# One 256 KB block per group of token tiles for x, normalised rows and result; twelve output adds inside the second FFN

## The chip, the cores and the metric

The kernel runs on one core of a Trainium2 chip. The metric is the device time in microseconds of one execution, as the median of several runs. Work is spread over TensorE (PE), VectorE (DVE), ScalarE (ACT), GpSimd (POOL) and the queues from which DMAs are issued: SyncE's (SP), ScalarE's (ACTq) and GpSimd's (POOLq). One engine's instructions run in the order in which they are written; engines wait for each other by semaphores.

## The reference

Input x has 4 sequences of 512 tokens with 128 features, 2048 tokens in all. Three residual steps follow each other, each on a normalised copy of x:

```python
x = x + 0.5 * ffn(layernorm(x))     # top-1 mixture of 8 experts, 128 -> 512 -> 128
x = x + attn(layernorm(x))          # q * ema_scan(v), normalised, gated, projected
x = x + 0.5 * ffn(layernorm(x))     # the same experts and router again

def ffn(x):
    probs = softmax(x @ w_router); sel = argmax(probs); wgt = max(probs)
    for e in range(8):
        y = relu(x @ w1[e] + b1[e]) @ w2[e] + b2[e]
        out += (sel == e) * wgt * y
```

## The kernel before

A token tile is 128 tokens, one on each partition; there are NT = 16 of them, in NG = 4 groups of TG = 4 (one group is one sequence). In SBUF, `XIO[:, t, :]` holds x of tile t and later the result, `XN` the normalised rows, `X` the running sum.

Each FFN runs sparsely. Routing gives every token a slot; slots come in NJ = 23 tiles of 128, and one slot tile belongs to one expert. The normalised rows are stored to DRAM (`xn_rows`, 4 DMAs of 256 KB, `store_xn`), and POOL gathers the 128 rows of each slot tile back into `xg` (line 308, 23 indirect DMAs; an empty slot gives row 0). PE transposes a tile (`turn`, line 505), multiplies by W1 (`up`, 513) and by W2 (`down`, 523); ACT applies the relu (396); DVE copies the transposed tile (840), copies the expert's W1 into a ring (850), and adds the bias (`finish`, 855). SP stores each finished tile to `y_rows` (252), and POOL gathers the rows of each token tile back into `yg` (`gather_back`, 317). Token tile t waits there until slot tiles up to t + 7 have landed in DRAM. DVE then adds `yg`, weighted, to the running sum.

In the second FFN the last DIRECT = 3 slot tiles (20 to 22) are not gathered for token tiles 13 to 15: PE multiplies them by weight matrices (`near_rows`, 540) and DVE adds these (`add_near`, 915); the other tokens of these three token tiles come by a gather as before, in which every slot beyond tile 19 is clamped to one and the same row (line 819), and their add takes weight 0 for it (`far_w`, 896).

The order around the change is written out by hand. In the second FFN, DVE's `tile(1, j)` does `fetch_x(j + 2)`, `fetch_w1(j + 3)` and `finish(j)`, and the table `done` says which token tiles are added to the result after it (`combine_out`, 881). ACT issues two of the six stores of the result, behind `hidden(1, 21)` and `hidden(1, 22)`; SP issues four, behind the last `y_rows` store. Each store waits until DVE has counted its adds in `add_sb`. At the start, SP issues all loads: constants, x in three DMAs (group 0, group 1, groups 2 and 3 together), then HALF, W1, W2, B2. In DRAM, x, `xn_rows` and the result lie as `(p t) h`: row 16p + t, so one partition's 16 rows stand together (8 KB), and a DMA of one group takes 2 KB from each 8 KB.

Of the kernel before, what the change touches and what calls it, by code (L numbers as in the profile page):

```python
# [13 lines left out]
P = 128  # L14
H = 128
T = 2048
NT = T // P
SEQ = 512
NG = T // SEQ
TG = SEQ // P  # L20
# [11 lines left out]
T_DIRECT = NT - DIRECT  # L32
# [14 lines left out]
D_TRI, D_SHARE, D_ONES, D_MASK, D_TOK = 0, 128, 256, 384, 384 + E * NR  # L47
# [8 lines left out]
def program(nc, x, w1, b2, w2, attn, const, half, out):  # L56
    with ExitStack() as ctx:
        def sb(name, shape, dt=F32):
            return ctx.enter_context(nc.sbuf_tensor(name, shape, dt))
# [4 lines left out]
        def sem(name):  # L64
            return ctx.enter_context(nc.semaphore(name))

        def sems(name, n):
            return [sem(f"{name}{i}") for i in range(n)]

        xn_dram = [nc.dram_tensor(f"xn_rows{k}", [T, H], F32, kind="Internal").ap() for k in range(2)]  # L70
        y_dram = [nc.dram_tensor(f"y_rows{k}", [NJ * P, H], F32, kind="Internal").ap() for k in range(2)]

        xn_rows = [d.rearrange("(p t) h -> p t h", p=P) for d in xn_dram]
        x_rows = x.rearrange("(p t) h -> p t h", p=P)
        out_rows = out.rearrange("(p t) h -> p t h", p=P)


        X = sb("X", [P, NT, HX])
# [1 line left out]
        XIO = sb("XIO", [P, NT, H])  # L80
# [119 lines left out]
        x_in = sems("x_in", 3)  # L200
# [23 lines left out]
        add_sb, out_st = sem("add_sb"), sem("out_st")  # L224
# [13 lines left out]

        @block.sync
        def _(sp):  # L240
            def load_x(g0, g1, sem_):
                c = slice(g0 * TG, g1 * TG)
                sp.dma_start(XIO[:, c, :], x_rows[:, c, :]).then_inc(sem_, 16)

            def store_xn(g):
                sp.wait_ge(xn_sb[1], g + 1)
                sp.dma_start(xn_rows[1][:, g * TG:(g + 1) * TG, :],
                             XN[:, g * TG:(g + 1) * TG, :]).then_inc(xn_out[1], 16)

            def store_y(k, j):  # L250
                sp.wait_ge(y_sb[k], j + 1)
                sp.dma_start(y_dram[k][j * P:(j + 1) * P, :], ys[:, j, :]).then_inc(y_out[j], 16)

            def store_out(t0, t1):
                sp.wait_ge(add_sb, t1)
                sp.dma_start(out_rows[:, t0:t1, :], XIO[:, t0:t1, :]).then_inc(out_st, 16)

            sp.dma_start(CST[:, :], const).then_inc(cst_in, 16)

            load_x(0, 1, x_in[0])  # L260
            load_x(1, 2, x_in[1])
            load_x(2, NG, x_in[2])
            sp.dma_start(HALF[:, :], half).then_inc(half_in, 16)
            sp.dma_start(W1[:, :, :], w1.rearrange("e p n -> p e n")).then_inc(w1_in, 16)
            sp.dma_start(W2[:, :, :], w2.rearrange("e p n -> p e n")).then_inc(w2_in, 16)
            sp.dma_start(B2[:, :, :].rearrange("p e n -> p (e n)"), b2.partition_broadcast(P)).then_inc(b2_in, 16)

            for j in range(NJ):
                store_y(0, j)

            for g in range(NG):
                store_xn(g)

            for j in range(NEAR):
                store_y(1, j)
            store_out(8, 12)
            store_out(12, 14)
            store_out(14, NT - 1)
            store_out(NT - 1, NT)
            sp.wait_ge(out_st, 16 * 6)  # L280
# [64 lines left out]
        def _(act):  # L345
            def store_xn(g):
                act.wait_ge(xn_sb[0], g + 1)
                act.dma_start(xn_rows[0][:, g * TG:(g + 1) * TG, :],
                              XN[:, g * TG:(g + 1) * TG, :]).then_inc(xn_out[0], 16)

            def store_out(t0, t1):
                act.wait_ge(add_sb, t1)
                act.dma_start(out_rows[:, t0:t1, :], XIO[:, t0:t1, :]).then_inc(out_st, 16)

            def evacuate(n, g, bank_):
                act.wait_ge(xt_ps[n], g + 1)
# [35 lines left out]
            def hidden(k, j):  # L392
                u = j % 2
                act.wait_ge(h_ps[k], j + 1)
                for c in range(FC):
                    nc.scalar.activation(hid[:, u, c * P:(c + 1) * P], psH[u][:, c * P:(c + 1) * P], ACT.Relu,  # L396
                                         bias=w1c[:, j % RING, F + c:F + c + 1]).then_inc(h_sb[k], 1)
# [16 lines left out]
            for g in range(NG):  # L414
                normalise(0, g)
                store_xn(g)
# [34 lines left out]
            for j in range(NJ):  # L451
                hidden(1, j)
                if j == 12:
                    act.wait_ge(direct_ps, 1)
                    nc.scalar.copy(by_lane[:, 0:3, :].rearrange("p n l -> p (n l)"), psD[:, 0:3 * P]
                                   ).then_inc(by_lane_sb, 1)
                if j == 14:
                    act.wait_ge(direct_ps, 2)
                    nc.scalar.copy(by_lane[:, 3:6, :].rearrange("p n l -> p (n l)"), psQ[:, 0:3 * P]
                                   ).then_inc(by_lane_sb, 1)  # L460
                if j == 21:
                    store_out(0, 4)
            store_out(4, 8)

        @block.tensor
        def _(pe):
# [187 lines left out]
                turn_x(XIO, g, first_bank(g), xt_ps[0])  # L654
            pe.wait_ge(idle_sb, 2)
            pe.wait_ge(rw_sb, 1)
            pe.wait_ge(x_in[2], 16)
            for g in range(2, NG):
                turn_x(XIO, g, first_bank(g), xt_ps[0])
                route(g - 2)  # L660
# [51 lines left out]
        def _(dve):  # L712
# [23 lines left out]
            def ln_stats(n, g):  # L736
                dve.wait_ge(order, ln_sums(X if n else XIO, g))
                ln_aggr(n, g)
# [152 lines left out]
            def combine_out(t):  # L891
                if t < T_DIRECT:
                    combine(1, t).then_inc(add_sb, 1)
                else:
                    dve.wait_ge(yg_in[t], 32)
                    v.scalar_tensor_tensor(XIO[:, t, :], yg[:, t, :], far_w[:, t - T_DIRECT:t - T_DIRECT + 1],
                                           X[:, t, 0:H], ALU.mult, ALU.add).then_inc(add_sb, 1)
# [87 lines left out]
            ln_stats(0, 0)  # L985
            dve.wait_ge(x_in[1], 16)
            ln_stats(0, 1)
            dve.wait_ge(x_in[2], 16)
            ln_stats(0, 2)
            dve.wait_ge(cst_in, 16)  # L990
            choose_first(0)
# [63 lines left out]
            routing(1, chosen)  # L1055
            start_ffn(1)

            done = {16: (0, 1), 17: (1, 2), 18: (2, 3), 19: (3, 4), 20: (4, 6), 21: (6, 8), 22: (8, 10)}
            for j in range(NJ):
                tile(1, j)  # L1060
                if j == 3:
# [2 lines left out]
                    weights_by_token(j - 4)  # L1064
                for t in range(*done.get(j, (0, 0))):
                    combine_out(t)
            for t in range(10, T_DIRECT):
                combine_out(t)
            for t in range(T_DIRECT, NT):
                added = add_near(t)  # L1070
# [50 lines left out]
```

## Time and profile before

| | us |
|---|---|
| median of 3 runs (lowest, highest) | 179.62 (179.59, 180.12) |
| the profiled execution's own time | 179.33 |
| its span in the profile | 177.5 |
| PE busy | 161.3 (91%) |
| DVE busy | 111.8 (63%) |
| POOL busy | 97.4 (55%) |
| ACT busy | 90.0 (51%) |
| granted clock of PE, mean | 0.988 |

The span is the time from the first to the last event of the profile; 1.8 us of the execution lie around it. A busy share is a mean over stages; which engine or transfer ends last in a stage is read from the chain of waits.

### The profile page before, as it was taken

The page shows a single profiled execution, that of the slowest core. Times are in us where ns is not written, and L with a number is a line of the kernel's source. Part 1 is how long each engine was busy: PE and PEld are TensorE (multiplying, and loading weights), DVE is VectorE, ACT ScalarE, POOL GpSimd, SP SyncE. Part 2 cuts the span into 40 slices and gives each one's busy share as a digit, 9 for nine tenths or more (in the row PEclk, how much of TensorE's full clock was granted, in tenths as well). Part 3 has the DMA queues.
Part 4 walks back from the last instruction along what each step waited for, and adds up shares of the span by engine and source line. Part 5 has one row for each costly group of instructions (what it writes and reads, how often), then busy time and mean ns, then how long its engine had stood idle before and what let it go on. Part 6 is the DMA issues. An engine that isn't in the chain of part 4 may idle for free.

```text
span 177.5 us, 4080 instructions
## 1 busy us (share of the span) xinstructions
PE 161.3 (91%) x1183; PEld 133.9 (75%) x1183; DVE 111.8 (63%) x434; ACT 90.0 (51%) x276; POOL 97.4 (55%) x117
## 2 busy tenths in 40 slices
PE   7597998999999799999999998998999999999930
PEld 3495444999999699956867784454899999999920
DVE  1637975445654388678798997985447654455460
ACT  3238522665665556863626453860665665566500
POOL 5250217777777758573334060507777777765640
PEclk9999999999999999999999999999999999999995
DMA  4999941232368622320000011031223349532471
GB/s 98 302 402 409 350 136 44 64 86 78 92 76 61 118 79 57 89 64 15 15 0 4 0 59 61 6 118 43 60 80 86 84 76 69 116 92 78 119 183 40
DMA packets 13812, 17.80 MB, mean 100 GB/s; under 512 B 2304, under 2 KB 8448, under 8 KB 13792
## 3 DMA queue, kind: packets, MB, share of 16 engines
q1 hardware_dynamic: 10288, 10.52, 17.6%
q0 software_dynamic: 2496, 5.12, 17.4%
q10 hardware_dynamic: 1008, 1.90, 3.2%
q8 instruction: 11, 0.18, 0.4%
q14 instruction: 9, 0.07, 0.2%
HBM read 11.57 MB, written 5.96 MB: 99 GB/s over the span
## 4 chain that ended last, share of the span: by engine, by line
PE 54%; DVE 15%; DMA 14%; POOL 7%; issue 6%; SPq 1%; POOLq 1%; ACT 0%; DVEq 0%
PE psH L513 16%; PE psY L523 14%; DMA yg<-y_rows,slot_row 5%; POOL xg L308 5%; DMA XIO<-x 4%; PE psH L608 3%; DMA xg<-xn_rows,row_of_slot 3%; PE psT L505 2%; PE psV L574 2%; PE psD L591 2%; DMA y_rows<-ys 2%; POOL yg L317 2%; PE psD L480 2%; PE psQ L574 2%; DVE lane_oh L812 2%
## 5 line engine op out<-in xcount | busy, mean ns | idle before, releaser
L396 ACT ACTIVATE hid<-psH,w1c 128x128 f32<-128x128 f32 x184 | 52.5, 368 | 41.9 <-PE psH L513 41.0
L308 POOL DMA_INDIRECT xg<-xn_rows,row_of_slot x46 | 44.8, 974 | 24.3 <-issue 12.8
L513 PE MATMUL psH<-xgt,w1c 128*128 128x128 f32 x368 | 49.0, 276 | 0.1
L523 PE MATMUL psY<-W,hid 128*128 x352 | 46.7, 276 | 0.0
L513 PEld LDWEIGHTS psH<-xgt,w1c 128*128 128x128 f32 x368 | 44.8, 192 | 1.0 <-DVE w1c L850 0.5
L523 PEld LDWEIGHTS psY<-W,hid 128*128 128x128 f32 x352 | 42.8, 192 | 0.1
L317 POOL DMA_INDIRECT yg<-y_rows,slot_row x32 | 30.6, 958 | 13.4 <-DMA y_rows<-ys 7.1
L850 DVE COPY w1c<-W 128x516 f32 x46 | 20.8, 451 | 18.5 <-issue 6.4
L855 DVE TENSOR_TENSOR ys<-psY,B 128x128 f32<-128x128 f32 x44 | 12.8, 290 | 21.6 <-PE psY L523 18.9
L293 POOL TENSOR_TENSOR rstd<-vare,neg_half 128x4 f32<-128x4 f32 x12 | 12.5, 1038 | 23.7 <-DVE vare L745 23.5
L469 PE MATMUL psH<-idle 128*128 128x512 f16 x84 | 18.9, 380 | 0.0
L505 PE MATMUL psT<-CST,xg 128*128 128x128 f32 x46 | 12.8, 278 | 3.0 <-DVE xgt L840 1.5
L469 PEld LDWEIGHTS psH<-idle 128*128 128x128 f16 x84 | 8.2, 99 | 9.2
L840 DVE COPY xgt<-psT 128x128 f32<-128x128 f32 x46 | 13.0, 283 | 2.9 <-PE psT L505 2.7
L387 ACT ACTIVATE XN<-X,nmr,rstd 128x128 f32<-128x128 f32 x32 | 13.2, 485 | 1.3 <-POOL nmr L295 1.2
L505 PEld LDWEIGHTS psT<-CST,xg 128*128 128x128 f32 x46 | 6.7, 145 | 5.2 <-issue 4.1
L301 POOL TENSOR_TENSOR rstd_y<-vary,neg_half 128x4 f32<-128x4 f32 x4 | 4.1, 1016 | 10.5 <-DVE vary L945 10.5
L469 PE MATMUL psV<-idle 128*128 128x512 f16 x21 | 7.2, 461 | 1.2 <-DVE idle L977 1.2
L387 ACT ACTIVATE XN<-XIO,nmr,rstd 128x128 f32<-128x128 f32 x16 | 6.6, 483 | 2.4 <-POOL nmr L295 1.5
L404 ACT ACTIVATE gate<-psG 128x512 f32<-128x512 f32 x4 | 2.4, 597 | 9.3 <-PE psG L574 9.3
L357 ACT COPY XT<-psT 128x512 f32<-128x512 f32 x4 | 2.3, 585 | 8.3 <-PE psT L473 8.3
L881 DVE SCALAR_TENSOR_TENSOR X<-yg,half_w,XIO 128x128 f32<-128x128 f32 x16 | 5.2, 342 | 1.7 <-DMA yg<-y_rows,slot_row 1.7
(169 smaller groups left out, 198.6 us busy)
## 6 DMA issues: line engine op xcount, KB each, us to landing
y_rows<-ys SPq DMA_DIRECT2D x43, 64.0 KB, 1.7
W<-w SPq DMA_DIRECT2D x1, 2064.0 KB, 11.2
W<-w SPq DMA_DIRECT2D x1, 2048.0 KB, 16.4
xn_rows<-XN ACTq DMA_DIRECT2D x4, 256.0 KB, 5.0
xn_rows<-XN SPq DMA_DIRECT2D x4, 256.0 KB, 2.4
xg<-xn_rows,row_of_slot POOLq DMA_INDIRECT x46, 2.8
XIO<-x SPq DMA_DIRECT2D x2, 256.0 KB, 4.9
XIO<-x SPq DMA_DIRECT2D x1, 512.0 KB, 6.4
```

Source lines behind the costliest of these rows:

```text
L293: nc.gpsimd.tensor_tensor(rstd[:, c], vare[:, c], neg_half[:, :], ALU.pow).then_inc(pow_sb, 1)
L308: pool.indirect_dma_start(out=xg[:, j, :], out_offset=None, in_=xn_dram[k], in_offset=bass.IndirectOffsetOnAxis(ap=row_of_slot[:, j:j + 1] ...
L317: pool.indirect_dma_start(out=yg[:, t, :], out_offset=None, in_=y_dram[k][0:ready * P, :], in_offset=bass.IndirectOffsetOnAxis(ap=slot_row ...
L387: last = nc.scalar.activation(XN[:, t, :], source[:, t, 0:H], ACT.Identity, scale=rstd[:, t:t + 1], bias=nmr[:, t:t + 1])
L396: nc.scalar.activation(hid[:, u, c * P:(c + 1) * P], psH[u][:, c * P:(c + 1) * P], ACT.Relu, bias=w1c[:, j % RING, F + c:F + c + 1]).then_ ...
L469: nc.tensor.matmul(bank_[:, :], idle[:, 0:P], idle[:, :], start=True, stop=True)
L505: nc.tensor.transpose(psT[:, 0:P], xg[:, j, :], ident).then_inc(xg_ps[k], 1)
L513: last = nc.tensor.matmul(psH[j % 2][:, c * P:(c + 1) * P], w1c[:, j % RING, c * P:(c + 1) * P], xgt[:, j % HRING, :], start=True, stop=True)
L523: last = nc.tensor.matmul(y_bank(j)[:, 0:H], hid[:, j % 2, c * P:(c + 1) * P], W2[:, bass.ds(e, 1), c * H:(c + 1) * H].rearrange("p e n -> ...
L840: v.tensor_copy(xgt[:, j % HRING, :], psT[:, 0:P]).then_inc(xg_sb[k], 1)
L850: v.tensor_copy(w1c[:, j % RING, :], W1[:, e, :].rearrange("p e n -> p (e n)")).then_inc(w1_sb[k], 1)
L855: v.tensor_tensor(ys[:, j, :], y_bank(j)[:, 0:H], B2[:, e, :].rearrange("p e n -> p (e n)"), ALU.add).then_inc(y_sb[k], 1)
```

## The change

x, `xn_rows` and the result lie as `(g p i) h` in DRAM: group g is one block of 256 KB, in which partition p has 4 rows (2 KB) one behind the other. The table of row numbers (`D_TOK`) and the host's reshapes follow. x is loaded in four DMAs of 256 KB; the last two count on one semaphore, which its two users now wait on for 32. In the second FFN the adds of token tiles 0 to 11 stand behind slot tiles 15 to 21, where those of 0 to 9 stood behind 16 to 22. ACT's two stores stand one slot tile earlier.

```diff
-        xn_rows = [d.rearrange("(p t) h -> p t h", p=P) for d in xn_dram]
-        x_rows = x.rearrange("(p t) h -> p t h", p=P)
-        out_rows = out.rearrange("(p t) h -> p t h", p=P)
+        group_rows = "(g p i) h -> p g i h"
+        xn_rows = [d.rearrange(group_rows, g=NG, p=P) for d in xn_dram]
+        x_rows = x.rearrange(group_rows, g=NG, p=P)
+        out_rows = out.rearrange(group_rows, g=NG, p=P)
...
-            def load_x(g0, g1, sem_):
-                c = slice(g0 * TG, g1 * TG)
-                sp.dma_start(XIO[:, c, :], x_rows[:, c, :]).then_inc(sem_, 16)
+            def load_x(g, sem_):
+                sp.dma_start(XIO[:, g * TG:(g + 1) * TG, :], x_rows[:, g, :, :]).then_inc(sem_, 16)
...
-                sp.dma_start(out_rows[:, t0:t1, :], XIO[:, t0:t1, :]).then_inc(out_st, 16)
+                sp.dma_start(out_rows[:, t0 // TG, t0 % TG:t0 % TG + t1 - t0, :], XIO[:, t0:t1, :]).then_inc(out_st, 16)
...
-            load_x(0, 1, x_in[0])
-            load_x(1, 2, x_in[1])
-            load_x(2, NG, x_in[2])
+            for g in range(NG):
+                load_x(g, x_in[min(g, 2)])
...
+                if j == 20:
+                    store_out(0, 4)
                 if j == 21:
-                    store_out(0, 4)
-            store_out(4, 8)
+                    store_out(4, 8)
...
-            pe.wait_ge(x_in[2], 16)
+            pe.wait_ge(x_in[2], 32)
...
-            done = {16: (0, 1), 17: (1, 2), 18: (2, 3), 19: (3, 4), 20: (4, 6), 21: (6, 8), 22: (8, 10)}
+            done = {15: (0, 1), 16: (1, 3), 17: (3, 4), 18: (4, 6), 19: (6, 8), 20: (8, 10), 21: (10, 12)}
...
-            for t in range(10, T_DIRECT):
+            for t in range(12, T_DIRECT):
                 combine_out(t)
...
-    half[:, D_TOK:D_TOK + NT] = NT * np.arange(P)[:, None] + np.arange(NT)
+    half[:, D_TOK:D_TOK + NT] = TG * np.arange(P)[:, None] + SEQ * (np.arange(NT) // TG) + np.arange(NT) % TG
```

On DVE, the last slot tiles of the second FFN and what follows them, before (`ys` is a `finish`, 881 an output add, 915 `add_near`, 896 the adds of token tiles 13 to 15):

```order
L881 SCALAR_TENSOR_TENSOR XIO<-yg,half_w,X 128x128 x2
L855 ISA
L855 TENSOR_TENSOR ys<-psY,B2 128x128
L881 SCALAR_TENSOR_TENSOR XIO<-yg,half_w,X 128x128 x2
L855 ISA
L855 TENSOR_TENSOR ys<-psT,B2 128x128
L881 SCALAR_TENSOR_TENSOR XIO<-yg,half_w,X 128x128 x5
L915 TENSOR_TENSOR X<-X,psD 128x128
L915 TENSOR_TENSOR X<-X,psQ 128x128
L915 TENSOR_TENSOR X<-X,psG 128x128
L896 SCALAR_TENSOR_TENSOR XIO<-yg,far_w,X 128x128 x3
```

and the same stretch now (the line numbers are one higher):

```order
L882 SCALAR_TENSOR_TENSOR XIO<-yg,half_w,X 128x128 x2
L856 ISA
L856 TENSOR_TENSOR ys<-psY,B2 128x128
L882 SCALAR_TENSOR_TENSOR XIO<-yg,half_w,X 128x128 x2
L856 ISA
L856 TENSOR_TENSOR ys<-psT,B2 128x128
L882 SCALAR_TENSOR_TENSOR XIO<-yg,half_w,X 128x128
L916 TENSOR_TENSOR X<-X,psD 128x128
L916 TENSOR_TENSOR X<-X,psQ 128x128
L916 TENSOR_TENSOR X<-X,psG 128x128
L897 SCALAR_TENSOR_TENSOR XIO<-yg,far_w,X 128x128 x3
```

Behind the last `finish` one output add is left of five; the four others moved in between the `finish` of slot tiles 15 to 21.

On ACT, the end of the second FFN before (`hid` is the relu, four to a slot tile):

```order
L459 COPY by_lane<-psQ 128x384
L396 ACTIVATE hid<-psH,w1c 128x128 x28
L353 DMA out<-XIO 128x512
L396 ACTIVATE hid<-psH,w1c 128x128 x4
L353 DMA out<-XIO 128x512
L57 UNCONDITIONAL_BRANCH
```

and now:

```order
L459 COPY by_lane<-psQ 128x384
L396 ACTIVATE hid<-psH,w1c 128x128 x24
L353 DMA out<-XIO 128x512
L396 ACTIVATE hid<-psH,w1c 128x128 x4
L353 DMA out<-XIO 128x512
L396 ACTIVATE hid<-psH,w1c 128x128 x4
L57 UNCONDITIONAL_BRANCH
```

Both stores of the result stand one slot tile (four relus) earlier, and the second one has a slot tile's relus behind it.

## Rows read from the trace of the kernel before

**Rows 1.** The page: busy time and share of each engine.

```profile
PE 161.3 (91%) x1183; PEld 133.9 (75%) x1183; DVE 111.8 (63%) x434; ACT 90.0 (51%) x276; POOL 97.4 (55%) x117
```

**Rows 2.** The chain of waits, 160 to 178: start us, us, what.

```profile
162.44 1.52 DMA y_rows<-ys
...
164.22 0.94 POOL yg L317
...
165.90 1.17 POOLq L57
...
169.87 4.00 DMA yg<-y_rows,slot_row
...
173.90 0.35 DVE XIO L896
```

**Rows 3.** DMA issues, whole run: count, KB each, median us from issue to landing.

```profile
y_rows<-ys SPq DMA_DIRECT2D x43, 64.0 KB, 1.7
...
yg<-y_rows,slot_row POOLq DMA_INDIRECT x32, 2.6
...
out<-XIO SPq DMA_DIRECT2D x2, 64.0 KB, 1.8
```

**Rows 4.** DMA issues from 168.5 to 169.

```profile
out<-XIO ACTq DMA_DIRECT2D x1, 256.0 KB, 2.7
yg<-y_rows,slot_row POOLq DMA_INDIRECT x1, 3.5
```

**Rows 5.** DMA issues from 170.2 to 170.6, the store among them.

```profile
out<-XIO SPq DMA_DIRECT2D x1, 256.0 KB, 2.7
```

**Rows 6.** DMA issues from 147 to 148.5: the last two gathers of normalised rows.

```profile
xg<-xn_rows,row_of_slot POOLq DMA_INDIRECT x2, 5.8
```

**Rows 7.** Timeline of DVE, 163 to 172: start, us, what, [idle before and its end].

```profile
163.38 0.43 DVE L850 COPY w1c<-W 128x516 f32 x1 [0.51 <-ACT hid L396]
...
164.01 0.29 DVE L855 TENSOR_TENSOR ys<-psY,B 128x128 f32<-128x128 f32 x1 [0.20 <-PE psY L523]
...
164.22 0.34 DVE L881 SCALAR_TENSOR_TENSOR XIO<-yg,half_w,X 128x128 f32<-128x128 f32 x1
...
167.91 0.61 DVE L881 SCALAR_TENSOR_TENSOR XIO<-yg,half_w,X 128x128 f32<-128x128 f32 x2
...
169.16 1.40 DVE L881 SCALAR_TENSOR_TENSOR XIO<-yg,half_w,X 128x128 f32<-128x128 f32 x5
...
171.19 0.35 DVE L896 SCALAR_TENSOR_TENSOR XIO<-yg,far_w,X 128x128 f32<-128x128 f32 x1
```

**Rows 8.** Timeline of ACT's queue and PE, 164 to 166.

```profile
164.92 0.34 ACTq L353 DMA_DIRECT2D out<-XIO  x1
...
165.60 1.06 PE L513 MATMUL psH<-xgt,w1c 128*128 128x128 f32 x8
```

**Rows 9.** Timeline of SP's queue at the start.

```profile
1.16 1.37 SPq L243 DMA_DIRECT2D XIO<-x  x3
...
3.05 0.43 SPq L264 DMA_DIRECT2D W<-w  x1
3.52 0.98 SPq L265 DMA_DIRECT2D W<-w  x1
```

**Rows 10.** Busy time by stretch, 2 to 8.5; the last number is GB/s.

```profile
2.00:3.50 1.50, 1.50 (x5) 0.67 (x4) 0.00 (x0) 0.21 (x2) 0.94 (x1) 1.00 0.80 242
3.50:5.50 2.00, 1.08 (x4) 0.49 (x3) 0.17 (x1) 0.00 (x0) 0.00 (x0) 1.00 0.68 96
5.50:8.50 3.00, 1.97 (x8) 1.57 (x8) 2.44 (x17) 1.11 (x2) 0.83 (x1) 1.00 0.96 347
```

**Rows 11.** The chain of waits, 0 to 10.

```profile
2.10 6.45 DMA XIO<-x
```

**Rows 12.** Timeline of DVE and PE, 60 to 62, in the first FFN.

```profile
60.74 0.35 DVE L881 SCALAR_TENSOR_TENSOR X<-yg,half_w,XIO 128x128 f32<-128x128 f32 x1 [1.73 <-DMA yg<-y_rows,slot_row]
...
61.75 0.30 PE L505 MATMUL psT<-CST,xg 128*128 128x128 f32 x1 [1.29 <-DVE xgt L840]
```

More of the change, by code:

```diff
@@ L240, in _ @@
         def _(sp):
-            def load_x(g0, g1, sem_):
-                c = slice(g0 * TG, g1 * TG)
-                sp.dma_start(XIO[:, c, :], x_rows[:, c, :]).then_inc(sem_, 16)
+            def load_x(g, sem_):
+                sp.dma_start(XIO[:, g * TG:(g + 1) * TG, :], x_rows[:, g, :, :]).then_inc(sem_, 16)
             def store_xn(g):
                 sp.wait_ge(xn_sb[1], g + 1)
-                sp.dma_start(xn_rows[1][:, g * TG:(g + 1) * TG, :],
+                sp.dma_start(xn_rows[1][:, g, :, :],
                              XN[:, g * TG:(g + 1) * TG, :]).then_inc(xn_out[1], 16)
@@ L347, in store_xn @@
                 act.wait_ge(xn_sb[0], g + 1)
-                act.dma_start(xn_rows[0][:, g * TG:(g + 1) * TG, :],
+                act.dma_start(xn_rows[0][:, g, :, :],
                               XN[:, g * TG:(g + 1) * TG, :]).then_inc(xn_out[0], 16)
@@ L352, in store_out @@
                 act.wait_ge(add_sb, t1)
-                act.dma_start(out_rows[:, t0:t1, :], XIO[:, t0:t1, :]).then_inc(out_st, 16)
+                act.dma_start(out_rows[:, t0 // TG, t0 % TG:t0 % TG + t1 - t0, :], XIO[:, t0:t1, :]).then_inc(out_st, 16)
             def evacuate(n, g, bank_):
@@ L987, in _ @@
             ln_stats(0, 1)
-            dve.wait_ge(x_in[2], 16)
+            dve.wait_ge(x_in[2], 32)
             ln_stats(0, 2)
@@ L1103 @@
     half[:, D_MASK:D_MASK + E * NR] = np.tile(np.arange(NR) > 0, E)
-    half[:, D_TOK:D_TOK + NT] = NT * np.arange(P)[:, None] + np.arange(NT)
+    half[:, D_TOK:D_TOK + NT] = TG * np.arange(P)[:, None] + SEQ * (np.arange(NT) // TG) + np.arange(NT) % TG
     arrays = {
-        "x": np.ascontiguousarray(a["L0_attn_x"].reshape(NT, P, H).transpose(1, 0, 2).reshape(T, H)),
+        "x": np.ascontiguousarray(a["L0_attn_x"].reshape(NG, TG, P, H).transpose(0, 2, 1, 3).reshape(T, H)),
         "w1": np.ascontiguousarray(np.concatenate([w1, b1], axis=2)),
@@ L1119 @@
     r = run_bass_kernel_spmd(nc, [arrays], core_ids=[0])
-    return r.results[0]["out"].reshape(P, NT, H).transpose(1, 0, 2).reshape(a["L0_attn_x"].shape)
+    return r.results[0]["out"].reshape(NG, P, TG, H).transpose(0, 2, 1, 3).reshape(a["L0_attn_x"].shape)
```

## The prediction, written before the changed kernel ran

> **What bounds the kernel now.** I read the busy shares first: PE 91%, DVE 63%, POOL 55% [rows 1]. These say that PE is the engine to feed, but not what ends the run, so I read the chain of waits next, at its two ends, where the change works. At the end PE is no longer on it. The reader is to see that the chain leaves PE and DVE with the store of a finished slot tile (162.44, 1.52 us), passes through POOL, which issues the last gathers one behind the other (164.22, a wait of its queue at 165.90), and ends in the gather of token tile 15: issued at 169.87, landed 4.00 us later. DVE's last add follows at 173.90 [rows 2]. After it come only its own 0.35 us, a 64 KB store (1.8 us to landing [rows 3]) and the end of the program. So the end is set by (a) when POOL issues the last gather and (b) how long that gather takes. DVE's adds are not on this path: it waits for the gathers.
>
> Third view, the DMA issues. A gather into `yg` takes 2.6 us from issue to landing in the median [rows 3]; that of token tile 14 took 3.5 [rows 4], that of tile 15 took 4.0 [rows 2]. Two things can lengthen them. First, stores of the result are in flight then: ACT's second one (256 KB) issued at about the same moment as the gather of tile 14 [rows 4], SP's first (256 KB) 0.4 us behind the gather of tile 15 [rows 5], and more behind it. Second, the rows: in tiles 14 and 15 many lanes are clamped to one and the same row (line 819). The last two gathers of normalised rows, whose empty slots all read row 0, took 5.8 us in the median with no result store in flight [rows 6]; so rows that repeat are slow by themselves, and no edit here touches that.
>
> At the start the chain is the load of x: the third x DMA, issued at 2.10, lands after 6.45 us, at 8.55 [rows 11], and all of PE's router work hangs on it. In the stretches the reader is to see a hole: 242 GB/s from 2 to 3.5, 96 from 3.5 to 5.5, 347 from 5.5 to 8.5 [rows 10]. Had the two middle microseconds moved data at 347, x would have landed 2.0 × (1 − 96/347) = 1.45 us earlier. SP issued W1 at 3.05 and W2 at 3.52 [rows 9], just ahead of the hole.
>
> **The change part by part.** *Output adds and stores.* The adds of tiles 0 to 11 now lie inside slot tiles 15 to 21. First, do they find their data? DVE reaches tile 11 as the second add behind slot tile 21, at 167.91 + 0.3 [rows 7]; its gather was issued at 164.22 [rows 2], plus the median 2.6 gives 166.8: 1.4 us to spare, the least of all twelve, as tile t needs slot tile t + 7 and the others stand further behind theirs. Second, do they delay DVE's own work in the tile? Slot tiles 15, 16, 18 and 19 get one add more. Two adds take 0.61 against 0.34 for one [rows 7], so 0.27 us each. Ahead of `finish(19)` DVE had only 0.20 us of idle time, because the last W1 copy stood 0.51 us idle before it [rows 7]; that half microsecond follows the copy of the transposed tile, and if it moves with it, `finish(19)` ends 0.27 − 0.20 = 0.07 us later. Its store is waited for by POOL's queue [rows 2], so this counts: bounds 0 (the idle time shrinks) to 0.27, I take 0.05. The last up-projection, at 165.60 [rows 8], needs the tile copied behind the adds of slot tile 19: these begin at 164.22 [rows 7], take 0.61, and the copy 0.28, so it has half a microsecond left. PE loses nothing.
>
> ACT's first store is issued behind the relu of slot tile 20, when tile 3 has long been added. The second takes the place of the first, at about 164.9 [rows 8], and needs tile 7, whose add ends at 164.22 + 0.61 = 164.83. The relus behind it wait for PE anyway. SP's first store waits for tile 11, now done at 167.91 + 0.61 = 168.52 and not behind the adds at 169.16 to 170.56 [rows 7]: it is issued near 168.6 and takes the place of the store that stood beside the gather of tile 14 [rows 4]. Thus tile 14's gather keeps one 256 KB store beside it, and tile 15's gather loses its own. SP's next store (128 KB) waits for tile 13's add, at 171.19 before [rows 7]. Four adds of those at 169.16 go, which would be 4 × 0.27 = 1.1 us; but `add_near` waits for PE and tile 12 for its gather, so I count half a microsecond: that store is issued near 171.1 and its data come when the last gather is under way.
>
> What is that worth? Below by nothing: 0, if the repeated row alone sets the 4.0 us. Above by 4.0 − 2.6 = 1.4, if the stores alone do. The nearest row is tile 14's gather, with repeated rows and one store beside it: 3.5. I take 4.0 − 3.5 = 0.5 us. As a bound on the store itself: 256 KB at 347 GB/s [rows 10] keep the 16 DMA engines busy for 0.76 us. The Trainium skill (DMA: Bandwidth & Descriptors, Queues, rings and completion order) says that each DMA engine takes its queues in turn, a whole packet at a time, so a gather's share on an engine would stand behind at most one packet of a store and not behind the store as a whole; the trace agrees in that the excess, 0.5, is below the 0.76 of a whole store.
>
> Against this stands what the earlier stores now meet: ACT's two are in flight while slot tiles 18 and 19 go to DRAM, which the chain waits for (1.52 us to landing in rows 2). Bounds 0 and two stores' time, 1.5 us; the second one's place (164.92) held a store of the same size before [rows 8] and the chain beside it was the one shown, so only the first is new. I take 0.05.
>
> *Layout.* Stores: 64 KB to `y_rows`, one block in DRAM, took 1.7 us, and 64 KB to the result, 512 B from every 8 KB, took 1.8 [rows 3]. So a block is worth 0.1 us at most on the last store; I take 0. The gathers read the same 512 B rows from other places: bounds ±0.1 on the first gather of each FFN, taken as 0. x: the last two groups come in two DMAs where they came in one, one more issue on SP, 1.37/3 = 0.46 us [rows 9], which also moves HALF, W1 and W2 back by that; none of these is waited for by then. Bounds for x: 0.46 later, if the issue counts; 1.45 earlier, if the 8 KB pitch makes the hole. I take 0: the stretch from 5.5 on moved x in the same layout at 347 GB/s [rows 10], so the pitch is not slow as such, and the queue is full when the fourth DMA joins it. The hole begins just behind the issue of W1, and would move with it. The Trainium skill (DMA: Bandwidth & Descriptors, Latency and other measured facts) has HBM reads slow down at row pitches of some MiB, not yet at 512 KiB, and advises contiguous blocks; by that too an 8 KB pitch costs nothing. The same page (Rules for kernel authors) would have few large transfers and not many small ones, which speaks against the split; by that the sum would be −0.4 + 0.46, about no change.
>
> *Sum.* −0.5 + 0.05 + 0.05 = −0.4 us, from the profiled execution's 179.33 to 178.9. That execution lies 0.3 us below the median of the runs, 179.62, so the forecast is 179.2.
>
> **The rivals.** *The pitch was the hole.* Then x lands 1.45 us earlier, PE starts as much earlier, and the whole chain behind it moves: −0.4 − 1.45, 177.8. For it: the hole is the one stretch in which x alone was read. Against it: 347 GB/s at the same pitch later, and W1's issue just ahead of it.
>
> *No gain at the end.* The repeated row sets the last gather, stores or not: 0 to +0.1, 179.7. For it: 5.8 us without any store [rows 6]. Against it: tile 15's gather against tile 14's. The same time results if the stores now collide with the gather in another way.
>
> *Slower: the earlier stores stand before the chain.* ACT's first store now lands on the stores of slot tiles 18 and 19 and the gathers behind them; each microsecond there passes through POOL to the last gather. With the two 256 KB stores in full (2 × 0.76), no gain at the end and the 0.1: 181.2; it decides from 0.5 us of delay on, 180.2. For it: the chain waits for exactly these DMAs. Against it: one store of two stood there before. What DVE waiting for a gather inside an FFN costs is seen in the first FFN (1.73 us of idle time, 1.29 for PE [rows 12]), but at slot tile 21 that would pass into the slack ahead of 173.90.
>
> **How the numbers follow.** Runs of this kernel tell about 0.3%, 0.54 us, from no change: faster means below 179.08, slower above 180.16. Forecast (0.5 ± 0.3 at the end, x where it was): 178.8 to 179.6, chance 0.55, of which 0.21 lies below 179.08. Pitch: 0.15, all faster. No gain: 0.20, of which 0.05 is faster through smaller gains of x or the gathers, and 0.01 slower. Slower rival, or x later by its 0.46 and more: 0.10. Together faster 0.41, same 0.48, slower 0.11. The range goes from the pitch rival's time, 177.8, to 180.0, in which the bounds of x's issue and of the first `finish` lie.
>
> **What would show it.** Right: the last gather takes about 3.5 us and DVE's last add comes about 3.5 us behind its issue, SP's first store is issued near 168.6, and x still lands near 8.5 with a hole that begins behind W1's issue. Wrong: the hole is gone (the pitch), the last gather takes 4.0 with no store beside it (the repeated row), or POOL issues the last gather later than 169.9 counted from the same start (the stores before the chain, or `finish(19)`).

## The result, and the profile after

The changed kernel took 177.71 us in the median of 20 runs (176.87 to 179.92), the kernel before 179.65 in 20 (178.63 to 181.02): ratio 0.9893, 95% interval 0.9867 to 0.9919. Faster by 1.1%, just below the predicted range (177.8 to 180.0). All ratios here leave out the slow executions of a kernel, those more than 1.5% above its fastest, so they can differ from the ratio of the medians. The profiled execution took 177.77 us, its span is 176.0 (before 179.33 and 177.5): 1.5 us less.

Line numbers after are one higher from line 243 on. I read the start first, as the pitch rival had to show there. The chain of waits of the changed kernel, 0 to 10 (start us, us, what):

```profile
2.58 4.97 DMA XIO<-x
7.54 0.14 issue
7.68 1.09 PE psH L474 x4
```

x has landed at 7.54, not 8.55 [rows 11]: 1.0 us sooner, although its last load was issued 0.48 later. The busy time by stretch (last number GB/s) shows where:

```profile
2.00:3.50 1.50, 1.50 (x5) 0.63 (x4) 0.00 (x0) 0.21 (x2) 0.94 (x1) 1.00 0.95 310
3.50:5.50 2.00, 1.25 (x8) 0.85 (x7) 1.33 (x9) 0.59 (x1) 0.00 (x0) 1.00 1.00 253
5.50:8.50 3.00, 1.48 (x8) 1.27 (x9) 2.34 (x16) 0.59 (x1) 1.77 (x3) 0.80 1.02 344
```

The hole of 96 GB/s [rows 10] is filled to 253, and the stretch ahead of it moves 310, not 242. POOL's first gather comes at 24.58, before at 26.04. That is 1.46 sooner; the 0.46 beyond x is PE. The timeline of PE before, then after (start, us, line, operation), the last transposes of x and the router's matmuls on them:

```profile
11.27 1.06 PE L473 MATMUL psY<-CST,XIO 128*128 128x128 f32 x4
12.12 1.32 PE L480 MATMUL psD<-router,XT 128*128 128x128 f32 x8
```

```profile
10.27 0.83 PE L474 MATMUL psY<-CST,XIO 128*128 128x128 f32 x4
10.93 1.06 PE L481 MATMUL psD<-router,XT 128*128 128x128 f32 x8
```

What comes ahead of these, from the landing of x on, takes the same in both (four transposes in 1.09, eight matmuls in 1.92 us); these two groups take 0.46 less. The granted clock after reads 0.50 from 8 to 10 (the lower level, 1.2 GHz), behind two waits of PE for x of 1.59 and 0.67 us, then 0.64 from 10 to 11 and 1.00 (2.4 GHz) from 11 on. Before, the column (third from the end in the lines below, first before, then after) reads 1.00 from 8 to 13, but equal work took as long as at 0.50 after, and these two groups longer; so by the durations PE was at the lower level there too, and left it later. The 0.46 is not all the change's: in a second trace of the changed kernel (e17 below) only 0.27 of it is there.

```profile
9.00:10.00 1.00, 1.00 (x7) 1.00 (x6) 0.97 (x8) 0.19 (x1) 0.90 (x1) 1.00 1.05 409
```

```profile
9.00:10.00 1.00, 1.00 (x6) 1.00 (x6) 0.32 (x4) 0.39 (x1) 0.77 (x2) 0.50 1.03 388
```

From there the lead is carried to the end: the first gather of the second FFN comes at 117.94 (before 119.65), the last gather of all at 168.34 (before 169.87). The chain after, 160 to 176:

```profile
160.82 1.88 DMA y_rows<-ys
...
162.97 1.07 POOL yg L317
...
164.36 1.17 POOLq L57
...
168.34 2.49 DMA yg<-y_rows,slot_row
...
170.86 0.35 DVE XIO L897
```

The last gather takes 2.49 us, not 4.00 [rows 2], so DVE's last add comes 3.0 us sooner, at 170.86 and not 173.90. But the span is only 1.5 us shorter. Half of that lead went nowhere; the end of the program tells where. These are rows of line 57, the program's end, on the queues (count, ns, first start us), before and then after:

```profile
L57 POOLq DRAIN  x1: 11392/11392/11392, 165.9 to 165.9; - x1
...
L57 SPq DRAIN  x1: 7/7/7, 176.1 to 176.1; - x1
```

```profile
L57 POOLq DRAIN  x1: 11365/11365/11365, 164.4 to 164.4; - x1
...
L57 SPq DRAIN  x1: 7/7/7, 173.0 to 173.0; - x1
```

POOL's DRAIN ends at 165.9 + 11.39 = 177.3 before and at 164.4 + 11.37 = 175.8 after, and the span 0.2 us later. SP, which waits for the stores of the result, was done at 176.1 before (1.2 us to spare) and at 173.0 after (2.8 to spare). The last waits of SP's queue, before and after, say the same (the profile names PE's queue as what ended them; they end where POOL's DRAIN ends):

```profile
SPq L57 <- PEq L57: 1.4, 1, 1.4
```

```profile
SPq L57 <- PEq L57: 2.9, 1, 2.9
```

This says that POOL sets the end; runs below test it. From the issue of the last gather to the end of the span it is 177.5 − 169.87 = 7.63 us before and 176.0 − 168.34 = 7.66 after, though one gather took 4.00 us and the other 2.49.

The adds and stores went as planned. Timeline of DVE after:

```profile
164.50 0.67 DVE L882 SCALAR_TENSOR_TENSOR XIO<-yg,half_w,X 128x128 f32<-128x128 f32 x2
...
166.29 0.60 DVE L882 SCALAR_TENSOR_TENSOR XIO<-yg,half_w,X 128x128 f32<-128x128 f32 x2
...
168.39 0.35 DVE L882 SCALAR_TENSOR_TENSOR XIO<-yg,half_w,X 128x128 f32<-128x128 f32 x1 [0.76 <-DMA yg<-y_rows,slot_row]
```

No add inside a slot tile waits for its gather; only tile 12's, behind the last one, does. And the stores (DMA issues 166.5 to 171.5; before, 256 KB took 2.7 [rows 4, 5]):

```profile
out<-XIO SPq DMA_DIRECT2D x1, 256.0 KB, 2.2
```

### The profile page after: what moved, and what is told of

Its sections match the earlier page's. It is cut to its first block, busy times and chain, and to the rows that moved or that the text cites. A ratio compares the mean times of both kernels' runs of the same rounds, so it can differ in the third digit from the quotient of the medians.

```text
span 176.0 us, 4081 instructions
## 1 busy us (share of the span) xinstructions
PE 159.8 (91%) x1183; PEld 132.7 (75%) x1183; DVE 111.9 (64%) x434; ACT 90.2 (51%) x276; POOL 97.9 (56%) x117
## 4 chain that ended last, share of the span: by engine, by line
PE 49%; DVE 15%; POOL 13%; DMA 10%; issue 8%; SPq 1%; POOLq 1%; ACT 0%; DVEq 0%
PE psH L514 13%; PE psY L524 12%; POOL xg L308 12%; DMA yg<-y_rows,slot_row 4%; PE psH L609 3%; DMA XIO<-x 3%; PE psV L575 2%; PE psD L592 2%; PE psT L506 2%; POOL yg L317 2%; PE psQ L575 2%; DVE lane_oh L813 2%; DMA xg<-xn_rows,row_of_slot 2%; PE psD L481 1%; PE psG L575 1%
```

## The experiments

Each ratio is to the kernel before on the same chip, with its 95% interval. Two theories stood at first. *Start*: x in blocks lands sooner, and the rest is worth nothing. *End*: earlier adds and stores shorten the last gather, and that is the gain.

**Which part carries it.** `e1_layout` is the changed kernel with adds and stores as before; `e2_schedule` has only these:

```diff
-            done = {16: (0, 1), 17: (1, 2), 18: (2, 3), 19: (3, 4), 20: (4, 6), 21: (6, 8), 22: (8, 10)}
+            done = {15: (0, 1), 16: (1, 3), 17: (3, 4), 18: (4, 6), 19: (6, 8), 20: (8, 10), 21: (10, 12)}
-                if j == 21:
+                if j == 20:
                     store_out(0, 4)
-            store_out(4, 8)
+                if j == 21:
+                    store_out(4, 8)
```

> The changed kernel with the adds and stores where they were before: only the layout in blocks and the four loads of x. Theory start (the gain comes from x landing earlier; the program's end waits for the DRAIN of POOL's queue, which ends 7.4 us behind the issue of the last gather, so that the landing of this gather counts for nothing): 177.7 us, as the changed kernel, x landing near 7.5, POOL's first gather about 1 to 1.5 us earlier than before. Theory end (the prediction's: the last gather lands sooner because fewer stores stand beside it): at most half of the gain, 179 or above.

> The kernel before with only the adds and stores of the changed one, old layout, three loads of x. Theory start: no change, 179.6, even if the last gather lands a microsecond sooner. Theory end: 178.5 to 179.1. If the last gather still takes 4.0 us here, the slow gathers of before came from the layout of the stores and not from when they were issued.

Measured: the layout alone 177.54, 0.9887 (0.9839 to 0.9936); the schedule alone 179.97, 1.0035 (0.9999 to 1.0071). The layout is all of the gain that can be told. In the schedule's trace the last gather did become short, and it brought nothing:

```profile
170.76 2.46 DMA yg<-y_rows,slot_row
```

```profile
L57 POOLq DRAIN  x1: 11352/11352/11352, 166.8 to 166.8; - x1
...
L57 SPq DRAIN  x1: 7/7/7, 175.5 to 175.5; - x1
```

POOL's DRAIN ends at 178.15, 2.6 us behind SP. The gather reads the same repeated rows as before, so the stores beside it made it long (4.00), not the rows. Their layout counts too: with the old schedule and the result in blocks the last gather took 3.15 (e1) and 3.08 us (e15 below).

The schedule also has a price, which the prediction's "slower" rival named. With two stores of the result in flight, the 64 KB store of slot tile 19 took 2.5 us here, before 1.5, and POOL, which waits for it ahead of the gather of token tile 12, issued this gather 0.9 later. Timeline of POOL, before and e2:

```profile
166.12 0.95 POOL L317 DMA_INDIRECT yg<-y_rows,slot_row  x1 [0.96 <-DMA y_rows<-ys]
```

```profile
167.02 0.94 POOL L317 DMA_INDIRECT yg<-y_rows,slot_row  x1 [1.64 <-DMA y_rows<-ys]
```

**Which part of the layout.** `e3_xblock`: x alone in blocks, three loads. `e4_four_loads`: four loads, x as before. `e12_xblock_four`: both. `e13_xnblock`: the normalised rows alone. `e14_pitch_8704`: x as before, but with a pitch of 17 rows (8704 B).

```diff
 e3, e12
-        x_rows = x.rearrange("(p t) h -> p t h", p=P)
+        x_rows = x.rearrange("(g p i) h -> p g i h", g=NG, p=P)
 e4, e12
-            load_x(2, NG, x_in[2])
+            load_x(2, 3, x_in[2])
+            load_x(3, NG, x_in[2])
 e13
-        xn_rows = [d.rearrange("(p t) h -> p t h", p=P) for d in xn_dram]
+        xn_rows = [d.rearrange("(g p i) h -> p g i h", g=NG, p=P) for d in xn_dram]
 e14 (x padded to 17 rows a partition)
-        x_rows = x.rearrange("(p t) h -> p t h", p=P)
+        x_rows = x.rearrange("(p t) h -> p t h", p=P)[:, 0:NT, :]
```

> The kernel before with x alone in blocks of 256 KB, still three loads (the third one of two blocks), everything else old. If the 8 KB pitch of x makes the hole between 3.5 and 5.5 us, the hole shrinks and x lands at 7.5 or earlier: 178.2 or below. If the split into four loads does it, x lands near 8.5 and the time is 179.6.

> The kernel before with x in four loads at the old pitch (2 KB out of every 8 KB), everything else old. The other half of the pair: if the split does it (the issue of W1 comes 0.46 us later), x lands near 7.5 and the time is near 178; if the pitch does, the hole stays, x lands at 8.5 to 9.0 and the time is 179.6 to 180.1.

> The kernel before with x in blocks and in four loads; xn_rows, the result and the schedule old. If x is the whole of the gain: 177.6, as the layout alone gave. If the layout of xn_rows or of the result carries part of it: 178.2, as x in blocks with three loads gave.

> The kernel before with only xn_rows in blocks. If the gathers' reads gain by it: 179.0 or below, the first gather of an FFN landing 0.3 us or more sooner than 2.6 to 2.8 us. If x is the whole of the gain: 179.5.

> The kernel before with x at a pitch of 17 rows instead of 16 (8704 bytes instead of 8192, one row unused); a load still takes 2 KB out of each pitch, from a stretch of 1 MB. If the hole comes from a pitch that is a power of two, it goes: 178.2 or below, as with x in blocks. If it comes from reading pieces spread over 1 MB, it stays: 179.5.

Measured: e3 178.2, 0.9945 (0.9912 to 0.9979); e4 180.0, 1.0027 (0.9991 to 1.0064); e12 178.55, 0.995 (0.9917 to 0.9983); e13 179.6, 1.0006 (0.9971 to 1.0041); e14 178.36, 0.998 (0.9943 to 1.0017). Blocks for x help, four loads without blocks and blocks for the normalised rows don't. The stretch from 3.5 to 5.5, with four loads at the old pitch, then in blocks:

```profile
3.50:5.50 2.00, 0.94 (x5) 0.54 (x4) 0.24 (x2) 0.00 (x0) 0.00 (x0) 1.00 0.67 165
```

```profile
3.50:5.50 2.00, 1.31 (x8) 0.91 (x7) 1.28 (x9) 0.58 (x1) 0.00 (x0) 1.00 0.99 258
```

The traces of all runs, those below too, agree: at the old pitch (before, e2, e4, e9, e13) x landed between 8.1 and 8.7, in blocks with four loads (eleven traces) between 6.9 and 7.9. e3's profiled execution, the slowest of its twelve, does not fit: 309 and 184 GB/s in the first two stretches, x landed at 8.23. That three loads in blocks land sooner is thus shown by no trace, only by the time.

With the pitch of 8704 B x landed at 7.82, as in blocks, and POOL's first gather came at 24.44 (302 and 201 GB/s in the two stretches). Its time can be told neither from no change nor from e12's. So this one trace speaks for the pitch of 8192 B itself, and against pieces spread over 1 MB, as what makes the hole; why it does stays open.

**Is it W1's issue?** `e9_w1_behind_x` takes away what the prediction blamed: W1 is issued only when x has landed.

```diff
             load_x(2, NG, x_in[2])
+            sp.wait_ge(x_in[2], 16)
```

> The kernel before, old layout, with SP waiting for all of x ahead of the issue of W1 (so W1, W2 and B2 come some 5 us later; they are needed at 27 us and later). If the hole in the load of x between 3.5 and 5.5 us comes from the issue of W1 and W2, as the prediction had it, it vanishes: x lands near 7, 178.3 or below. If the 8 KB pitch of x makes it, the hole stays at the same place and the time is 179.6 or a little above.

Measured: 180.68, 1.0079 (1.0049 to 1.0108), and the hole stays, with no W1 near it:

```profile
2.00:3.50 1.50, 1.50 (x5) 0.60 (x4) 0.00 (x0) 0.21 (x2) 0.94 (x1) 1.00 0.77 194
3.50:5.50 2.00, 1.08 (x4) 0.50 (x3) 0.17 (x1) 0.00 (x0) 0.00 (x0) 1.00 0.83 181
5.50:8.50 3.00, 2.00 (x9) 1.63 (x9) 2.00 (x14) 0.63 (x2) 0.36 (x1) 1.00 0.58 228
```

```profile
8.35 0.38 SPq L265 DMA_DIRECT2D W<-w  x1
```

W1's issue at 8.35 marks the landing of x: 8.3, hardly sooner than the 8.55 of before. The means above hide the shape of the hole; cut otherwise, e9 shows it, and the changed kernel has none there:

```profile
3.00:4.50 1.50, 1.50 (x6) 0.66 (x4) 0.17 (x1) 0.00 (x0) 0.00 (x0) 1.00 0.72 66
5.00:6.50 1.50, 0.05 (x1) 0.05 (x1) 0.07 (x1) 0.00 (x0) 0.00 (x0) 1.00 1.03 400
```

```profile
3.00:4.50 1.50, 1.50 (x10) 1.02 (x8) 0.38 (x3) 0.00 (x0) 0.00 (x0) 1.00 1.10 285
```

So the old pitch is not slow throughout: from 5.0 to 6.5 x moves, with only HALF (134 KB) beside it, at 400 GB/s, after an almost empty stretch of 1.5 us. That stretch goes with the layout: from 3.0 to 4.5 the five traces at the old pitch have 66 to 109 GB/s, the twelve with x in blocks 219 to 300, the pitch of 8704 B 227.

The time of e9 does not bear on the hole. There the first gather waited for something else, the last store of the normalised rows, which was still on its way beside the late weights (chain of waits of e9):

```profile
20.19 6.49 DMA xn_rows<-XN
```

It landed at 26.68, and POOL's first gather followed at 27.53. The same store bounds what an earlier x can bring: in e15 below, x landed at 7.10 and PE was done with the router 1.9 us sooner than in the changed kernel, yet the first gather came at 24.61, no sooner than its 24.58 (chain of waits of e15):

```profile
18.48 5.28 DMA xn_rows<-XN
```

**What ends the run.** In the changed kernel, `e6_add_2us_later` puts five copies ahead of the last add, `e7_add_5us_later` ten; `e8_two_gathers_less` leaves out the last two gathers (and so part of the result of token tiles 14 and 15).

```diff
 e6 (e7: 10)
+                if t == NT - 1:
+                    for _ in range(5):
+                        step(v.tensor_copy(dg[:, 0, :], decay_row[:, :]))
 e8
-            gather_back(1, 0, NT)
+            gather_back(1, 0, NT - 2)
```

> The changed kernel with five copies of 128x512 on DVE (about 2.5 us) just ahead of the last add of the result. Theory drain (the program ends 7.65 us behind the issue of POOL's last gather): the last add and the last store come about 2 us later and the time stays, 177.7, since SP was done some 2.9 us ahead of the end. Theory landing (the end follows the last add): 179.5 or more.

> The same with ten copies (about 5 us). Theory drain: the last add comes some 4.5 us later, beyond the 2.9 us of slack, so the time rises by about 1.6 us, to 179.3. Theory landing: 182 or more. Together with the five copies it shows where the last add begins to count.

> The changed kernel without the gathers of token tiles 14 and 15 in the second FFN; their adds take what the first FFN left there, so this leaves out part of the result of these two tiles. POOL's last issue comes 2 x 1.25 = 2.5 us earlier. Theory drain: the end comes 2.5 us earlier, 175.2. Theory landing: the last add no longer waits for the last gather, only for the near rows, 0.5 to 0.8 us earlier, 177.0.

Measured: e6 178.11, 0.9933 (0.9895 to 0.9971); e7 178.48, 0.9939 (0.9908 to 0.9971); e8 175.43, 0.9796 (0.9742 to 0.985). In e7's trace the last add comes at 174.63, 3.77 us later than in the changed kernel, and the span is 177.0:

```profile
L57 POOLq DRAIN  x1: 11360/11360/11360, 164.4 to 164.4; - x1
...
L57 SPq DRAIN  x1: 7/7/7, 176.8 to 176.8; - x1
```

POOL is done at 175.8 as in the changed kernel, now SP is last: of 3.77 us, 2.8 vanish in the slack and 1.0 shows. The median, 178.48, stayed below the 179.3 foreseen; the 182 or more of a run that ends with the last add is excluded. In e8 POOL issues its last gather at 165.00, 3.3 us sooner, and the end follows it, at 172.5, 7.5 behind (time 175.43, 175.2 foreseen):

```profile
L57 POOLq DRAIN  x1: 8753/8753/8753, 163.5 to 163.5; - x1
...
L57 SPq DRAIN  x1: 7/7/7, 171.1 to 171.1; - x1
```

So the last gather's issue, plus about 7.6 us, sets the end as long as SP is not later. What POOL does in its DRAIN no run shows. `v1_four_direct` tried to use this: four slot tiles multiplied directly by PE, so that POOL's gathers wait for an earlier slot tile.

```diff
-DIRECT = 3
+DIRECT = 4
```

> The changed kernel with four slot tiles (19 to 22) instead of three taken directly by PE for token tiles 12 to 15: 10 weight matrices instead of 6, near rows in four PSUM banks. The last four gathers then wait for slot tile 18 and not 19, one tile of PE (1.9 us) earlier. Theory drain: POOL's last issue and with it the end come 1.9 us earlier less what the eight more matmuls and four more transposes of PE cost ahead of it: 176.0. Theory landing: the end follows DVE's last add, which then waits for the longer near rows: 177.5 or more.

Measured: 177.48, 0.9896 (0.9852 to 0.994), no better than the changed kernel. The timeline of POOL's last five gathers in it:

```profile
163.43 1.01 POOL L318 DMA_INDIRECT yg<-y_rows,slot_row  x1 [0.63 <-DMA y_rows<-ys]
164.75 0.95 POOL L318 DMA_INDIRECT yg<-y_rows,slot_row  x1 [0.30 <-issue]
...
168.50 0.95 POOL L318 DMA_INDIRECT yg<-y_rows,slot_row  x1 [0.31 <-issue]
```

The last wait for a slot tile's store now stands one gather earlier, at 163.43, and four gathers follow at POOL's own pace of 1.25 us; the last is issued at 168.50, no sooner than the 168.34 of the changed kernel.

**What else is in the layout.** x alone gave 0.995 twice, the whole 0.989 twice. Three kernels were measured on one chip: `e15_x_and_result` (e12 and the result in blocks), `e16_x_and_xn` (e12 and the normalised rows), and the changed kernel again.

```diff
 e15
-        out_rows = out.rearrange("(p t) h -> p t h", p=P)
+        out_rows = out.rearrange("(g p i) h -> p g i h", g=NG, p=P)
 e16: the line of e13
```

> x in blocks with four loads and the result in blocks; normalised rows, adds and stores as before. Theory A (x alone carries the gain; the rest between 0.995 and 0.989 is the phase of PE's clock at the start, that is chance): ratio near 0.991 to 0.995, the same as the copy with x and normalised rows, and within the interval of the changed kernel itself. Theory B (the result's layout matters too, as 2 KB pieces that stand together land sooner): ratio near 0.989, the copy with the normalised rows near 0.995; the offset between the first gather of the second FFN and the end must then have become shorter than before. Theory C (the normalised rows matter): 0.995 here.

> x in blocks with four loads and the normalised rows in blocks; result, adds and stores as before. Theory A (x alone): 0.991 to 0.995, equal to the copy with the result's layout. Theory C (the normalised rows in blocks land or are gathered sooner): 0.989, with a shorter time from POOL's first gather to its last. Theory B: 0.995.

> The changed kernel, once more, beside the two copies on one chip. Theory A: ratio 0.989 to 0.993, its interval overlaps those of both copies. Theories B and C: lower than one of the copies by 0.4% or more. In its trace x should land near 7.5 us, POOL's first gather come near 24.6 to 25, and the span end some 7.65 us behind the issue of the last gather, as in the runs so far.

Measured: 0.9956 (0.9919 to 0.9993), 0.993 (0.9885 to 0.9975), and 0.9957 (0.9916 to 0.9998) for the very kernel that gave 0.9893 before. The two measurements of one kernel lie as far apart as x alone and the whole, so nothing beside x is needed; a further 0.3% from the normalised rows is not excluded. The gain is 0.4% to 1.1%. Two sources of the spread show. e13, with x as before, had POOL's first gather at 25.29 in its trace (before 26.04), with x landing 0.3 us sooner and PE faster behind it. And from the first gather to the last the traces take 143.8 us (before), 143.7 (e4), 144.3 (e12) and 143.3 (e9), though these kernels differ only in the loads at the start.

**A version on what was learnt.** In `v2_no_repeated_rows` empty slots read 128 different rows, not all of them row 0. It aims at the first FFN, where DVE waits for a gather and PE for DVE [rows 12]; the changed kernel has the same wait.

```diff
-                v.tensor_copy(row_of_slot[:, :], psRow[:, 0:NJ]).then_inc(row_sb[k], 1)
+                step(v.tensor_scalar(spare_row[:, :], psRow[:, 0:NJ], 0.0, CST[:, C_SPARE:C_SPARE + 1], ALU.is_equal, ALU.mult))
+                v.scalar_tensor_tensor(row_of_slot[:, :], psRow[:, 0:NJ], -1.0, spare_row[:, :], ALU.add, ALU.add
+                                       ).then_inc(row_sb[k], 1)
...
+    const[:, C_SPARE] = NT * np.arange(P) + 1
...
-    half[:, D_TOK:D_TOK + NT] = TG * np.arange(P)[:, None] + SEQ * (np.arange(NT) // TG) + np.arange(NT) % TG
+    half[:, D_TOK:D_TOK + NT] = TG * np.arange(P)[:, None] + SEQ * (np.arange(NT) // TG) + np.arange(NT) % TG + 1
```

> The changed kernel, with the empty slots reading 128 different rows and not all of them row 0; DVE has one more instruction of 0.2 to 0.3 us in each routing. Theory (gathers of one repeated row are slow, and they matter where the first FFN's last gathers of normalised rows hold back the first gather into yg, for which DVE waits 1.79 us and PE 1.35 us): the gathers at the end of each list land in about 2.7 us in place of 5.8, DVE's wait at 59.4 us and PE's at 60.4 us all but go, and the time falls by about 0.9 us against the changed kernel, to 176.8 (ratio near 0.984). Rival (POOL's own pace, or the added instruction on the path from routing to the first gather, takes it back): the landings become short, yet the time stays within 0.3 us of the changed kernel.

Measured: 175.81 in the median, 0.9835 (0.9778 to 0.9892), 2.2 us below the changed kernel on that chip (178.01): the fastest kernel here that computes everything. The DMA issues from 50 to 53.5, the changed kernel and then this one:

```profile
xg<-xn_rows,row_of_slot POOLq DMA_INDIRECT x4, 5.5
```

```profile
xg<-xn_rows,row_of_slot POOLq DMA_INDIRECT x4, 3.0
```

The gather into `yg` no longer follows gathers of 5.5 us, and both waits are gone. PE in the changed kernel, and the same place in this one:

```profile
60.39 0.30 PE L506 MATMUL psT<-CST,xg 128*128 128x128 f32 x1 [1.35 <-DVE xgt L841]
```

```profile
59.96 0.27 PE L508 MATMUL psT<-CST,xg 128*128 128x128 f32 x1
```

This profiled execution was the slowest of its six (177.05): PE's granted clock was 0.92 from 24 to 45, after 2.46 us of waiting for the first gather, where the changed kernel's read 1.00. So the trace shows a wait of 1.35 us gone (1.62 in the changed kernel's second profile), and from the first gather to the last 143.02 us, not 143.76. The 2.2 rest on the medians of 6 and 12 runs; what makes up the rest is not settled.

## Why the prediction was wrong, step by step

- **The layout's term, taken as 0, is the gain.** The pitch rival (0.15) had the place: x landed 1.0 us sooner, where it had 1.45. That its time, 177.8, is nearly the result is luck: it holds 0.4 from the end, which was worth 0, and 0.45 too much for x, and it lacks the 0.46 of PE's clock. One reading failed, "the hole begins just behind the issue of W1": this was a coincidence, without that issue the hole stays (e9: 66 GB/s from 3.0 to 4.5). The other, 347 GB/s at the same pitch later, was W1 and x together, yet x without W1 moves as fast (e9: 400); what failed is the step from it, "so the pitch is not slow as such". Whether a layout is fast later does not say whether it makes the hole.
- **The page's rule, by which I held 8 KB for harmless.** The Trainium skill (DMA: Bandwidth & Descriptors, Latency and other measured facts) has the slow pitches at some MiB and advises contiguous blocks. The advice holds here. My step from it, that a pitch of 8 KB costs nothing, does not: it cost x 1.0 us and a 256 KB store 0.5 (2.7 against 2.2).
- **The split, +0.46 at most.** Its last load was indeed issued 0.48 later; alone it changed nothing that can be told (e4).
- **The end, −0.5.** The step that failed reads "So the end is set by (a) when POOL issues the last gather and (b) how long that gather takes". (a) is right, (b) wrong. The landing itself fell from 4.00 to 2.49, by the upper bound (1.4) and not by the 0.5 taken; at the end it is worth 0. Two signs stood in the profile. The add's end, 174.25, and the store's 1.8 give 176.05, and the span was 177.5: 1.4 us were unexplained. And "a wait of its queue at 165.90" [rows 2] was the start of POOL's DRAIN, which runs to the end.
- **The repeated row.** "Rows that repeat are slow by themselves" holds for `xg` (v2: 5.5 to 3.0) but did not set the last gathers of the run (e2: 2.46). Where it cost time, in the first FFN, I had the row in hand [rows 12] and used it only as a price.
- **Right:** the twelve adds find their data in the changed kernel; SP's first store at 166.92 (168.45 on the clock of before; 168.6 foreseen); PE loses nothing. Of the terms against it, 0.05 for the stores of the last slot tiles was too little in two traces: e2 lost 0.9 us there (store 2.5, before 1.5), and in e6 the store took 3.3 (1.6 and 1.7 in the changed kernel's two traces). In the time it can't be told: the schedule alone stands at 1.0035, touching 1.

## What to carry to other kernels

Add up the path to the end until it meets the span: a remainder of a microsecond is another engine that ends later, and work off the shown chain is then worth nothing. A rate that was read in a stretch is a mean over all transfers and moments in it; before it clears a layout of suspicion, let the transfer run alone and cut the stretch finer. A lead at the start is worth something only as far as the next thing that the chain waits for. An index that stands in for "nothing" should not be the same for all lanes.

## What was not expected of the hardware

- The program ended 7.5 to 7.8 us behind the issue of the last indirect gather in every run whose end POOL set (e1 176.5 − 168.73; e2 178.4 − 170.76; e8 172.5 − 165.00; v2 175.2 − 167.63), while these gathers landed after 2.40 (e17) to 4.25 us (e3).
- While x came in 2 KB pieces at a pitch of 8 KB, the DMAs moved 66 to 109 GB/s from 3.0 to 4.5 us in five traces, and 400 soon after (e9); with x in blocks 219 to 300 in the same stretch (W1 among it), at a pitch of 8704 B 227.
- Gathers in which many lanes read one row took 5.5 us to land (changed kernel, 50 to 53.5), with rows all different 3.0 (v2), and the gather into `yg` issued next took 5.24 us; in v2 those of 53 to 62 took 2.5 to 3.6.
